# Two adaptive layer norms of a fused attention and feed-forward kernel: the first feature-major, the second with its inverse root in the transposes

### What is the reference?

```python
# x: (32 sequences, 32 tokens, 256); cond: (32, 256)
x = x + attn(cond_block(x, cond))              # two small attentions, 16 heads of 16
# the large block that the change touches; H = 16 heads of DH = 128
ada = (cond @ ada_w + ada_b)[:, None, :]
shift1, scale1, gate1, shift2, scale2, gate2 = split(ada, 6)
x1  = ln(x) * (1 + scale1) + shift1            # ln: (x - mean) * rsqrt(var + 1e-6), over features
qkv = x1 @ qkv_w + qkv_b                       # 256 -> 3 * 2048
y   = x + gate1 * (attention(qkv) @ out_w + out_b)
x2  = ln(y) * (1 + scale2) + shift2
z   = y + gate2 * (gelu(x2 @ ffn_w1 + ffn_b1) @ ffn_w2 + ffn_b2)
return x + quantised_ffn(z)
```

### What does the change do?

First norm: the residual is also built feature-major and centred. `centre` (identity minus 1/256) times `xT`, plus a centred copy of `w_out2` (made by ScalarE) times `oT`, gives x minus its mean, transposed, in `yT_ps`. Squares of it are summed over the features by a matmul with ones; ScalarE makes the inverse root of the sum as a 128x128 tile, and VectorE scales, multiplies by the root and shifts. The token-major x1 is computed as well, later. Shift1, scale1 and shift2 are now computed as columns (4 sequences each, by `ada_columns`), and read with a broadcast over the tokens. Second norm: scale2 with its bias is accumulated in PSUM behind the heads and read from there; the subtracted and scaled tile is multiplied by a diagonal matrix of the inverse roots, which also transposes it, and shift2 is added when it is read out of PSUM. The six warm-up matmuls ahead of the second norm go. `rows` shrinks from 6 to 3 vectors, and the loads of it and of `ada_scale2` come later.

```diff
@@ loads
+            ("in_pack3", pack3[:, :], a["pack3"]),
+            ("in_w_qkv_g0", w_qkv[0][:, :, :, :], a["w_qkv"][0]),
             ("in_rows", rows[:, :], a["rows"]),
-            ("in_pack3", pack3[:, :], a["pack3"]),
-            ("in_ada2", ada_scale2[:, :, :], a["ada_scale2"]),
-            ("in_w_qkv_g0", w_qkv[0][:, :, :, :], a["w_qkv"][0]),
...
             ("in_w_out1", w_out[:, H // 2:H, :], a["w_out"][1]),
+            ("in_ada2", ada_scale2[:, :, :], a["ada_scale2"]),
@@ TensorE
-            def ada(c, first, end):
...
+            def gate(load, w, dst):
+                loaded(pe, load)
+                return accumulate(dst, [(cond_rep[:, k, :], w[:, k, :]) for k in range(KD)])
+            def ada_columns(n):
+                loaded(pe, f"in_ada{n // 4}")
+                w = ada_w[:, 0, :, n * P:(n + 1) * P] if n < 4 else ada_w[:, 1, :, (n - 2) * P:(n - 1) * P]
+                accumulate(adaT_ps[n], [(w[:, k, :], cond[:, k, :]) for k in range(KD)]).then_inc(sem("ada_made"), 1)
...
-            ada(0, 0, 2).then_inc(sem("shift1_made"), 1)
+            for n in range(3):
+                ada_columns(n)
...
             for c in range(2):
-                mm(y2_ps[c], xT[:, c, :], ident[:, :], start=True, stop=False)
-            ada(1, 0, 2)
+                mm(y2_ps[:, COLS[c]], xT[:, c, :], ident[:, :], start=(c == 0), stop=False)
+            gate("in_ada1", ada_w[:, 1, :, 0:D], gate1_ps).then_inc(sem("mod_made1"), 1)
+            pe.wait_ge(sem("centre_made"), 2)
+            def centred_x(c):
+                for k in range(KD):
+                    mm(yT_ps[c], centre[:, (c + k) % 2, :], xT[:, k, :], start=(k == 0), stop=False)
+            centred_x(0)
             head_out(2)
-            ada(0, 2, 4).then_inc(sem("scale1_raw"), 1)
-            loaded(pe, "in_w_out2")
+            centred_x(1)
+            ada_columns(3)
+            ada_columns(4)
+            pe.wait_ge(sem("w_centring"), 2 * KD)
             pe.wait_ge(sem("oT_kept2"), 1)
             for c in range(2):
                 for r in range(KD):
-                    last = mm(y2_ps[c], oT[:, r, :], w_out2[:, r, COLS[c]], start=False, stop=(r == KD - 1))
-                last.then_inc(sem("x1_made"), 1)
+                    last = mm(yT_ps[c], w_centred[:, r, COLS[c]], oT[:, r, :], start=False, stop=(r == KD - 1))
+                last.then_inc(sem("yT_made"), 1)
+            for k in range(KD):
+                pe.wait_ge(sem("y_squared"), k + 1)
+                mm(ss1_ps, ones[:, :], xsq[:, k, :], start=(k == 0), stop=(k == KD - 1)).then_inc(sem("ss1_made"), 1)
+            x1_part(0, 0)
+            x1_part(0, 1)
+            x1_part(1, 0)
+            x1_part(1, 1).then_inc(sem("x1_made"), 1)
+            ada_columns(5)
...
-            ada(1, 2, 4).then_inc(sem("mod_made1"), 1)
-            ada(2, 0, 1)
-            feature_major(1)
-            ada(2, 1, 2).then_inc(sem("mod_made_scale2"), 1)
             project_qk(0)
...
             project_out(NG - 1)
-            ada(2, 2, 4).then_inc(sem("mod_made_gate2"), 1)
+            mm(scale2_ps, ident[:, :], scale2_b, start=True, stop=False)
+            loaded(pe, "in_ada2")
+            for k in range(KD):
+                last = mm(scale2_ps, cond_rep[:, k, :], ada_scale2[:, k, :], start=False, stop=(k == KD - 1))
+            last.then_inc(sem("scale2_made"), 1)
+            gate("in_late", ada_gate2, gate2_ps).then_inc(sem("mod_made_gate2"), 1)
+            pe.wait_ge(sem("xm_made2"), 1)
+            pe.wait_ge(sem("diag_made"), 1)
+            for k in range(KD):
+                mm(xmT_ps[k], xm[:, k * P:(k + 1) * P], rstd_diag[:, :], start=True, stop=True).then_inc(sem("xmT_made2"), 1)
             sizes_spread(1)
-            keep_warm(6, 7)
-            feature_major(2)
@@ ScalarE
+            loaded(act, "in_w_out2")
+            for k in range(KD):
+                f(w_centred[:, k, :], w_out2[:, k, :], ACT.Copy, scale=-1.0 / D, accum_out=less_mean[:, k:k + 1]).then_inc(sem("w_centring"), 1)
...
             f(o2T[:, :, :], o2T_ps, ACT.Copy).then_inc(sem("o2T_kept"), 1)
+            act.wait_ge(sem("w_centring"), KD)
+            for k in range(KD):
+                f(w_centred[:, k, :], w_out2[:, k, :], ACT.Identity, bias=less_mean[:, k:k + 1]).then_inc(sem("w_centring"), 1)
...
-            inverse_root(rstd[:, 0:1], mv[:, 1:2], 1, eps6, "rstd1_made")
-            f(xmT[:, 0, :], xmT_ps[1][0], ACT.Copy).then_inc(sem("xmT_kept1_0"), 1)
+            keep_ada(3)
+            for k in range(KD):
+                act.wait_ge(sem("yT_made"), k + 1)
+                f(xsq[:, k, :], yT_ps[k], ACT.Square).then_inc(sem("y_squared"), 1)
+            act.wait_ge(sem("ss1_made"), KD)
+            inverse_root(rstd0[:, :], ss1_ps, D, eps6, "rstd1_made")
@@ VectorE
+            for k in range(KD):
+                dve.wait_ge(sem("y_squared"), k + 1)
+                mark(f"xm_scaled{k}", V.tensor_tensor(seqs(xn[:, k, :]), seqs(yT_ps[k]), by_seq_of(SCALE1, k), ALU.mult
+                                                      ).then_inc(sem("vector_steps"), 1))
+            dve.wait_ge(sem("rstd1_made"), 1)
+            for k in range(KD):
+                mark("xm_rms", V.tensor_tensor(xn[:, k, :], xn[:, k, :], rstd0[:, :], ALU.mult).then_inc(sem("vector_steps"), 1))
+                V.tensor_tensor(seqs(xmT[:, k, :]), seqs(xn[:, k, :]), by_seq_of(SHIFT1, k), ALU.add).then_inc(sem(f"xmT_kept1_{k}"), 1)
...
+            V.scalar_tensor_tensor(xm[:, :], xg[:, :], mv[:, 0:1], scale2_ps, ALU.subtract, ALU.mult).then_inc(sem("xm_made2"), 1)
+            dve.wait_ge(sem("rstd2_made"), 1)
+            V.tensor_scalar(rstd_diag[:, :], ident[:, :], rstd[:, 1:2], None, ALU.mult).then_inc(sem("diag_made"), 1)
+            for k in range(KD):
+                dve.wait_ge(sem("xmT_made2"), k + 1)
+                V.tensor_tensor(seqs(xmT[:, k, :]), seqs(xmT_ps[k]), by_seq_of(SHIFT2, k), ALU.add).then_inc(sem(f"xmT_kept2_{k}"), 1)
```

More of the change, by code:

```diff
@@ L44 @@
 PACK1 = {"xT": KD * N, "cond": KD * B, "b_emb": 2 * KD, "g_norm": KD, "gq": 1, "gk": 1, "even": 1, "odd": 1,
-         "b_qk2": 2 * KD, "b_out": KD}
-ROWS = {"ada_b": 5 * D, "out_b": D}
+         "b_qk2": 2 * KD, "b_out": KD, "ada_bT": 3 * KD}
+ROWS = {"gate1_b": D, "out_b": D, "scale2_b": D}
 LATE = {"gate2_w": KD * D, "gate2_b": D, "ffn_b2": D, "norm_w": D}
@@ L95, in build @@
         b_emb, g_norm, gq, gk = (part(pack1, AT1, n) for n in ("b_emb", "g_norm", "gq", "gk"))
-        even, odd, b_qk2, b_out = (part(pack1, AT1, n) for n in ("even", "odd", "b_qk2", "b_out"))
-        ada_b, out_b = part(rows, ATR, "ada_b"), part(rows, ATR, "out_b")
+        even, odd, b_qk2, b_out, ada_bT = (part(pack1, AT1, n) for n in ("even", "odd", "b_qk2", "b_out", "ada_bT"))
+        gate1_b, out_b, scale2_b = (part(rows, ATR, n) for n in ("gate1_b", "out_b", "scale2_b"))
         ada_gate2 = part(late, ATL, "gate2_w", KD)
@@ L117, in build @@
         bk2 = sb("bk2", [P, 2, KD])
-        mod = sb("mod", [P, 6 * D])
-        shift1, scale1, gate1, shift2, scale2, gate2 = (mod[:, i * D:(i + 1) * D] for i in range(6))
+        mod = sb("mod", [P, 2 * D])
+        gate1, gate2 = mod[:, 0:D], mod[:, D:2 * D]
+        adaT = sb("adaT", [P, 3, KD, B])
+        w_centred, less_mean = sb("w_centred", [P, KD, D]), sb("less_mean", [P, KD])
+        centre, rstd_diag = sb("centre", [P, 2, P]), sb("rstd_diag", [P, P])
         xsq, xn = sb("xsq", [P, KD, N]), sb("xn", [P, KD, N])
@@ L135, in build @@
         stats, mv, rstd = sb("stats", [P, 12]), sb("mv", [P, 2]), sb("rstd", [P, 2])
-        xm, xmod, xmT = sb("xm", [P, D]), sb("xmod", [P, D]), sb("xmT", [P, KD, N])
+        xm, xmT = sb("xm", [P, D]), sb("xmT", [P, KD, N])
         qh, kh = [sb(f"qh{j}", [P, HG, N]) for j in range(2)], [sb(f"kh{j}", [P, HG, N]) for j in range(2)]
@@ L184, in build @@
         o2T_ps = bank(2, KD, N, cols=KD * N)
-        y2_ps, y2_all = [bank(4, cols=P), bank(5, cols=P)], ps[:, 4:6, 0:P]
+        y2_ps, yT_ps, ss1_ps = bank(4, cols=D), [bank(5, cols=N), bank(6, cols=N)], bank(7, cols=N)
         FOLD_BANKS = (2, 3)
-        ada_ps, gate2_ps = [bank(0), bank(3), bank(2)], bank(6, cols=D)
-        xmT_ps = {1: [bank(6, cols=N), bank(7, cols=N)], 2: [bank(5, cols=N), bank(4, cols=N)]}
+        gate1_ps, gate2_ps = bank(3, cols=D), bank(6, cols=D)
+        scale2_ps = bank(0, cols=D)
+        adaT_ps = [bank(2 if n // 2 == 2 else 0, cols=3 * KD * B)[:, n * B:(n + 1) * B] for n in range(3 * KD)]
+        xmT_ps = [bank(5, cols=N), bank(4, cols=N)]
         kh_ps, qh_ps = [bank(0), bank(2)], [bank(1), bank(3)]
@@ L322, in _ @@
                     G.tensor_tensor(b_rest, rest, b_parts[:, j, :], ALU.subtract).then_inc(sem("b_parts_made"), 1)
+            G.tensor_scalar(centre[:, 0, :], ident[:, :], -1.0 / D, None, ALU.add).then_inc(sem("centre_made"), 1)
+            G.memset(centre[:, 1, :], -1.0 / D).then_inc(sem("centre_made"), 1)
             loaded(pool, "in_rows")
```

(95 more changed lines are left out.)

### What did one profiled run look like?

The page is one execution under the profiler, slowest core; times in us unless marked ns, Lnnn a source line. Parts: engine busy times, 40 slices in busy tenths (PEclk is TensorE's granted clock), DMA queues, the critical chain, the costliest instruction groups (busy, mean ns, idle before and its releaser), DMA issues.

```text
span 90.6 us, 2054 instructions; the slowest of 8 cores (90.1 to 90.6 us)
## 1 busy us (share of the span) xinstructions
PE 82.6 (91%) x803; PEld 64.0 (71%) x803; DVE 57.1 (63%) x156; ACT 33.9 (37%) x84; POOL 17.6 (19%) x49
## 2 busy tenths in 40 slices
PE   5988989989988899999999999999998999969960
PEld 1577768678866697697699669967884999525250
DVE  0748049613866642286287779978788965586860
ACT  5120487433430414359506540512007684306200
POOL 6776305984000024000000000000000800000000
PEclk9999999999999999999999999999999998888888
DMA  1999889999999999999999999971000000000002
GB/s 51 139 317 299 266 289 300 310 303 357 342 317 320 354 302 319 326 326 298 331 347 322 326 362 309 362 266 65 0 0 0 11 0 0 0 0 0 4 0 58
DMA packets 4188, 18.79 MB, mean 207 GB/s; under 512 B 593, under 2 KB 978, under 8 KB 3026
## 3 DMA queue, kind: packets, MB, share of 16 engines
q1 hardware_dynamic: 4034, 18.59, 64.7%
q10 hardware_dynamic: 144, 0.07, 0.3%
HBM read 18.52 MB, written 0.13 MB: 206 GB/s over the span
## 4 chain that ended last, share of the span: by engine, by line
PE 71%; DVE 14%; DMA 4%; issue 4%; ACT 3%; DVEq 0%; SPq 0%
PE ps L347 33%; PE ps L571 6%; PE ps L644 5%; DMA w_emb<-in_w_emb 4%; PE ps L624 4%; PE ps L560 3%; PE ps L580 2%; PE ps L422 2%; PE ps L525 2%; PE ps L353 2%; PE ps L550 2%; PE ps L440 2%; PE ps L497 1%; ACT vblk L697 1%; PE ps L503 1%
## 5 line engine op out<-in xcount | busy, mean ns | idle before, releaser
L347 PE MATMUL ps<-xmT,w_qkv_g 128*128 128x128 f32 x112 | 13.3, 277 | 0.0
L347 PEld LDWEIGHTS ps<-xmT,w_qkv_g 128*128 128x128 f32 x112 | 12.9, 192 | 0.1
L353 PE MATMUL ps<-warm 128*128 128x512 bf16 x36 | 11.2, 461 | 1.1 <-POOL eps L264 1.1
L353 PEld LDWEIGHTS ps<-warm 128*128 128x128 bf16 x36 | 4.0, 115 | 5.7 <-issue 4.0
L764 ACT ACTIVATE kh<-ps,pack 128x128 f32<-128x128 f32 x16 | 4.6, 368 | 8.8 <-PE ps L347 6.8
L347 PE MATMUL ps<-w_qkv_g,xmT 128*128 128x512 f32 x16 | 7.6, 599 | 0.0
L336 POOL TENSOR_TENSOR xc<-mod,late 128x256 f32<-128x256 f32 x1 | 0.7, 727 | 32.9 <-DVE mod L1081 32.9
L571 PE MATMUL ps<-w_out,aT 128*128 128x256 f32 x24 | 5.9, 388 | 0.0
L963 DVE TENSOR_TENSOR qh<-ps,pack 128x512 f32<-128x512 f32 x4 | 2.8, 692 | 3.8 <-PE ps L347 3.8
L571 PEld LDWEIGHTS ps<-w_out,aT 128*128 128x128 f32 x24 | 4.4, 190 | 1.0 <-issue 0.5
L992 DVE STREAM_TRANSPOSE hpT<-hpr 32x128 f32<-32x128 f32 x16 | 4.8, 303 | 0.3
(11 more groups left out here) (203 smaller groups left out, 164.1 us busy)
## 6 DMA issues: line engine op xcount, KB each, us to landing
w_qkv_g<-in_w_qkv SPq DMA_DIRECT2D x4, 1536.0 KB, 26.5
w_out<-in_w_out SPq DMA_DIRECT2D x2, 1024.0 KB, 33.3
w_ff<-in_w_ff SPq DMA_DIRECT2D x2, 1024.0 KB, 38.8
wgu<-in_w_gate_up SPq DMA_DIRECT2D x1, 1408.0 KB, 24.7
ada_w<-in_ada_w SPq DMA_DIRECT2D x2, 512.0 KB, 10.4
rows<-in_rows SPq DMA_DIRECT2D x1, 768.0 KB, 12.9
wdn<-in_w_down SPq DMA_DIRECT2D x1, 768.0 KB, 33.8
late<-in_late SPq DMA_DIRECT2D x1, 640.0 KB, 40.5
```

Of the source, the lines that this page charges most:

```text
L347: last = mm(dst, w, m, start=(k == 0), stop=(k == len(pairs) - 1))
L353: mm(ps[:, b, :], warm[:, :], warm[:, :].unsqueeze(1).broadcast_to([P, 4, P]), start=True, stop=True)
```

### What were the times without the change?

| what | value |
| --- | --- |
| time before, median of 3 runs | 92.19 us (92.06 to 92.43) |
| span of the profiled execution, slowest core | 90.6 us |
| spans of the 8 cores | 90.1 to 90.6 us |
| TensorE busy | 82.6 us, 91% |
| VectorE busy | 57.1 us, 63% |
| ScalarE busy | 33.9 us, 37% |
| share of the chain of waits: TensorE / VectorE / ScalarE | 71% / 14% / 3% |
| granted TensorE clock, 31.6 to 64 us / 70 to 90 us | 1.00 / 0.85 |

### What was expected?

The prediction took TensorE to bound the kernel around the change. Gains of 0.35 us in the first norm and 0.1 us in the second summed to 0.45 us, giving 91.7 us, 80% range 91.0 to 92.6.

### Faster or slower?

The kernel now needs 9.5% more time.

The changed kernel takes 101.25 us (median of 6 runs, 101.09 to 101.43), the kernel before beside it 92.37 us; the ratio is 1.095, 95% interval 1.090 to 1.101. It is 9 us slower.

What follows compares the result with a forecast made beforehand.

Steps and rivals of the forecast that it cites:

- First norm: From the projection to the first head matmul, 3.75 us was to become about 3.2; likeliest gain 0.35 us.
- Second norm: One diagonal of perhaps 0.2 us replaces two affine steps; scale2 right before the norm takes part back; gain 0.1 us.
- work that fits its pauses is free: TensorE hardly pauses between the two layer norms; work fitting its pauses was taken to cost nothing.
- the strongest way to slower: Added TensorE and ScalarE work ahead of oT and scale2 ends late, 0.6 us and 0.4 us, leaving 92.7 us.
- The chance of 0.19 given to slower: Chance that the whole kernel gets slower, 0.19, beside faster 0.49 and same 0.32.
- The forecast loss of 0.15 us ahead of the norm: Centred x adds half of 1.1 us ahead of the second attention output, where TensorE pauses only 0.35 us; costs 0.15 us.

### Why was the prediction wrong?

**The main cause.** The changed kernel puts 12 short matmul instructions (three column groups; 4 moving columns each, a whole 128x128 weight load ahead of every one) where 4 with 256 moving columns stood at 17.3 us. TensorE is then busy for all of 17.0 to 21.4 us (4.40 instead of 4.05 us; weight load 4.12 instead of 3.53), and near 22.7 us the granted clock of two or more cores falls from 1.00 to 0.81 and stays. With that one block put back to the wide form the changed kernel took 91.8 us, where with the short matmuls it took 101.3 and the kernel before 92.5 on the same chip; the 12 short matmuls alone, put into the kernel before, took it to 100.5 us. In core 0, which fell, the span grew by 8.2 us, mostly in the heads with the output projection: 41.41 us (31.98 to 73.39) instead of 34.78 (31.69 to 66.47), then the second norm and the first feed-forward matmuls (3.76 + 4.35 instead of 3.28 + 3.65, +1.2), and 0.4 elsewhere. The ends of that stretch in core 0 of the kernel after:

```profile
31.98 2.39 PE L546 MATMUL ps<-xmT,w_qkv_g 128*128 128x128 f32 x16
...
73.39 0.70 PE L632 MATMUL ps<-rows,ident 128*128 128x256 f32 x2
```

**The step that failed: the price of work in TensorE's pauses.** The prediction began with "work that fits its pauses is free" and priced each block by its duration at the present clock. The exchange at 17.3 us, 1.13 us of wide matmuls for 1.50 us of short ones ahead of a pause of 0.35 us, stood in its sum at nothing; with it the changed kernel took 9.5 us more than without (101.3 against 91.8). The clock before, 1.00 to 64 us and 0.85 behind 70 us, was taken as given; that a changed stream of TensorE work could bring the fall forward by 51 us was in neither the sum nor the strongest way to slower (92.7 us, late work ahead of the norms). The row to read was the late fall: all eight cores went to 0.81 at 74.0 to 74.8 us, and from 72 to 74 us core 0 had matmuls and weight loads busy for 2.00 of 2.00 us. The chance of 0.19 given to slower was for that other way. The Trainium skill (TensorE: Matmul & The Clock Gate, Part 1: The HAM clock gate) says that an all-core kernel should be budgeted at 1.95 GHz under sustained dense matmuls on the default power profile; by that rule the changed kernel runs as measured on its fallen cores (0.81 from 22.7 us), while its other four cores kept 1.00 and the kernel before kept 1.00 to 74 us on all eight, so here the rule held for part of the cores only.

**First norm: the direction right, the size less than half.** From the projection ahead of it to the first head matmul, 3.75 us was forecast to go down to 3.2; on a core that kept its clock it is 3.53. The sum matmul with its handovers took 0.57 us from the end of the last square, where about 0.38 was allowed (0.28 and two handovers of 0.05), and the logarithm and exponential of the 128x128 tile took 0.37 and 0.31 us, where 0.28 each was. The forecast loss of 0.15 us ahead of the norm didn't come: the projection starts at 27.64 us in core 2 after and at 27.63 before.

**Second norm: the wrong sign.** Forecast was 0.1 us less; from the output projection to the first feed-forward matmul it is 0.16 us more (3.29 to 3.45). A product with a diagonal takes two passes for each half where a transpose takes one, which hands the first half over 0.56 us after its start and not 0.36; the diagonal took 0.29 us, not 0.2; and scale2, ready late, adds a wait of 0.16.

**What is left at full clock.** The two norms give 0.06 us (0.22 less 0.16), not 0.45. On a chip where neither kernel's clock fell, the changed kernel with the wide block back took 1.002 times as long as the kernel before (0.998 to 1.006): no change that can be measured. On the chip where the kernel before has its late fall, the changed kernel with the wide block back is 0.7% faster, 91.8 against 92.5 us, and in its traced execution all eight cores have 1.00 from 74 to 87 us. By the comparison with the other chip that gain is the clock's and not the shorter chain's; what the late fall costs shows in a core of the changed kernel that escaped it, 6.5 us against 7.0 and 7.29 against 7.52 in the last stretches. Why the late fall stays away wasn't tried. The kernel with the wide block back also has other numbers in its first modulation columns, and so in all that follows the first norm, and whether these have a part in it isn't known.

**Open.** Whether it is the closed pause of 0.35 us or the run of weight loads that brings the early fall: kernels that separate the two (the wide block with 4 more wide matmuls behind it, and 8 short matmuls with a pause of 0.43 us behind them) ran only on chips where the 12 short matmuls didn't bring it either. On two of the three chips of the experiments the kernel before with the short matmuls showed no fall near 22.5 us (0 of 20 executions), so the 9 us belong to the kernel and to the chip together; the changed kernel itself ran only in the comparison of the result and on the one chip where they do, and fell in all 12 executions. What decides which pairs of cores fall is open too: in one execution four cores kept 1.00 with the same stretch as filled (4.40 us busy) as on the four that fell.

### What carries over to other kernels?

Where the clock row of a kernel on all cores shows a fall late in the span, ask of every change to TensorE's stream whether it may bring that fall forward, and don't price it by its duration alone: here one block of 1.5 us moved it from 74 to 22.7 us, and the heads behind it took 1.19 times as long (41.41 against 34.78 us), 6.6 us where the two norms together could give 0.06. Run such a kernel on more than one chip, as two of three here didn't show the early fall. Compare matmuls by weight loads and passes, not by moving columns only: 12 matmul instructions of 4 columns took 1.47 us, 4 of 256 columns 1.13 us. When a kernel's cores part into two groups of spans, read the granted clock of each core before any other row, and take the rest of the comparison from cores at the same clock.

### What did the runs show of the hardware that was not expected?

- The granted clock has a third level, 0.81 (1.95 GHz), held from its start to the end of the execution; from the first head matmul to the end of the output projection it made 41.4 us out of 34.8.
- It falls for neighbouring pairs of cores, not for a die: clocks by core in one execution were 0.988, 0.981, 0.856, 0.855, 0.856, 0.857, 0.993, 0.995.
- In the execution profiled after, the cores that didn't fall near 22.7 us had no fall at 74 us either, though they run the same feed-forward matmuls in which all eight cores fell in the kernel before (in core 2 weight load 2.00 of 2.00 us from 72 to 74 us in both kernels, then 1.00 against 0.81).
- Chips differ: the kernel before has the late fall in 11 of 13 executions on one chip and in none of 25 on each of two others, with 92.48, 91.92 and 91.83 us.
- A filled TensorE doesn't bring the fall by itself: on one chip 12 short matmuls kept it busy for 4.36 to 4.40 of 4.40 us on all eight cores and the clock stayed 1.00, on another the same kernel fell in 5 of 5 executions.
